# A value product by seven block products in a fused attention and feed-forward kernel

## The edit

In sub-blocks 1 to 15 the value product is split in two by tokens, by inner dimension and by outputs, and formed from seven block products with two token rows each, 14 products of 4 matmuls in place of 8 of 8. VectorE makes four sums of the input (`vsums`) and six additions (`vadd`) in each sub-block, ScalarE makes eight copies (`vcopy`), as before. Four combinations of the value weights are made once, in sub-block 0. ScalarE now also takes the rounding constant off and casts (`cast_unit`), so `ternary` loses its first operation on VectorE. Weight staging has two buffers instead of three; the abs sums lie in sub-blocks 1 to 4, the ternary ones in 5 to 13. The tile that is stored to `xmid` moves and shares its place with the sums, which therefore wait for that store. In sub-block 0 the masked scores come before the folds.

```diff
+def tern_unit(i, k):
+    u = 4 * (i - THETA_SUB - 2) + 2 + k
+    return u if 0 <= u < NUNIT else None
...
# TensorE
+            def vprod(P, i, r):
...
+                for kc in range(4):
+                    a = {1: xn[:, kc, tok], 2: xn[:, 4 + kc, tok], 4: xn[:, 4 + kc, x22],
+                         5: vop[:, 0, kc, tok], 6: vop[:, 1, kc, tok], 7: vop[:, 2, kc, tok],
+                         3: vop[:, 3, kc, tok]}[P]
+                    w = {1: wvs[:, kc, 0:SUB], 2: wvs[:, 4 + kc, 0:SUB], 3: wvs[:, 4 + kc, SUB:D],
+                         4: wvs[:, kc, SUB:D], 5: tw[0][:, kc, :], 6: tw[1][:, kc, :], 7: tw[2][:, kc, :]}[P]
+                    mm = e.matmul(bank[:], a, w, start=(P in (1, 2, 5) and kc == 0), stop=(kc == 3),
+                                  skip_group_check=True)
+                mm.then_inc(s_vp, 1)
...
-                for do in range(DC if i else 0):
...
-                    for kc in range(DC):
-                        mm = e.matmul(pb[do % 4][:], xn[:, kc, (do // 2) * 128:(do // 2 + 1) * 128],
-                                      wvs[:, kc, (do % 2) * 512:(do % 2 + 1) * 512],
-                                      start=(kc == 0), stop=(kc == DC - 1))
-                    mm.then_inc(s_v, 1)
+                if i >= 1:
+                    for P, r in V_ORDER[:13]:
+                        vprod(P, i, r)
+                    e.wait_ge(s_vo, 2 * i - 1)
# ScalarE
                 for do in range(DC):
                     e.wait_ge(s_p, 8 * i + do + 1)
                     e.copy(qs[:, do, :], pb[do % 4][:]).then_inc(s_pe, 1)
+                    if do == 1 and i >= 1 and i + 1 < nsub:
+                        squares1(i + 1)
+                    if do == 3 and aq[0] is not None:
                         abs_sum(aq[0])
+                    if do == 3 and t2 is not None:
+                        round_unit(t2)
...
+                    vcopy("1", i, 0)
...
+                    if t2 is not None:
+                        cast_unit(t2)
+                    vcopy("1", i, 1)
+                    vcopy("5", i, 0)
...
# VectorE
-                e.tensor_scalar(w[:, 0:4 * BL], stg[k % 3][:], ROUND, 1.0, ALU.subtract, ALU.min).then_inc(s_t0, 1)
-                e.wait_ge(s_t0, u + 1)
-                e.tensor_scalar(w[:, 0:4 * BL], w[:, 0:4 * BL], -1.0, None, ALU.max).then_inc(s_t1, 1)
+                e.wait_ge(s_cast, u + 1)
+                e.tensor_scalar(w[:, 0:4 * BL], w[:, 0:4 * BL], 1.0, -1.0, ALU.min, ALU.max).then_inc(s_t1, 1)
...
+                if i >= 1:
+                    vsums(i)
+                    if last:
+                        fquarter(0, 0)
+                    vadd("11", i, 0)
...
                     e.tensor_tensor(qs[:, dc, :], pv[dc % 2][:], gs[:, dc, :], ALU.mult).then_inc(s_go, 1)
...
+                    if i == 0 and dc in (1, 3):
+                        fold4(1, dc // 2)
+                    if i == 0 and dc in (2, 4):
+                        fold2(1, dc // 2 - 1)
+                    if dc == 1 and units[2] is not None:
+                        ternary(units[2])
+                    if dc == 6 and units[3] is not None:
+                        ternary(units[3])
+                    if last2:
+                        if dc == 0:
+                            fold_b(0, 0, 1)
+                            fold_c(0, 0, 1)
...
```

More of the change, by code:

```diff
@@ L27 @@
 BL = 512
-ABS_OF_SUB = {1: (0, 7), 2: (7, 14), 3: (14, 20), 4: (20, 26), 5: (26, 32)}
-TERN_PER_SUB = 4
-THETA_SUB = 5
+ABS_SUBS = (1, 2, 3, 4)
+THETA_SUB = 4
 ROUND = 12582912.0
+FST_DO = 4
 def abs_units(i):
[L36 to L41, removed]
+    return range(8 * (i - 1), 8 * i) if i in ABS_SUBS else range(0)
+def tern_unit(i, k):
+    u = 4 * (i - THETA_SUB - 2) + 2 + k
+    return u if 0 <= u < NUNIT else None
 def build_core_program(nsub=16):
@@ L105, in build_core_program @@
         s_wqk = [sem(f"s_wqk{c}") for c in range(4)]
-        s_stg = [sem(f"s_stg{j}") for j in range(3)]
+        s_stg = [sem(f"s_stg{j}") for j in range(2)]
+        s_tw = sem("s_tw")
+        s_vs = sem("s_vs")
+        s_vp = sem("s_vp")
+        V_ORDER = ((1, 0), (2, 0), (1, 1), (2, 1), (5, 0), (6, 0), (3, 0), (7, 0), (5, 1), (6, 1), (4, 0),
+                   (3, 1), (7, 1), (4, 1))
+        v_done = lambda i, P, r: 14 * (i - 1) + V_ORDER.index((P, r)) + 1
+        s_vc1 = sem("s_vc1")
+        s_vc5 = sem("s_vc5")
+        s_vcU = sem("s_vcU")
+        s_vo = sem("s_vo")
+        s_vd11 = sem("s_vd11")
+        s_vd12 = sem("s_vd12")
+        s_vd22 = sem("s_vd22")
         s_wst = [sem("s_wst0"), sem("s_wst1")]
@@ L242, in build_core_program @@
         wkn = bass.AP(prep, DC * D, [[38 * 512, 128], [D, DC], [1, D]])
-        stg = [at(f"stg{j}", [128, 2048], F32, 8 * j * KB) for j in range(3)]
+        stg = [at(f"stg{j}", [128, 2048], F32, 8 * j * KB) for j in range(2)]
         wt = [at(f"wt{j}", [128, 7 * BL], BF16, (24 + 7 * j) * KB) for j in (0, 1)]
         xb = at("xb", [128, DC, BLK], BF16, 0)
-        fsq = at("fsq", [128, DC, SUB], BF16, 16 * KB)
+        fsq = [at("fsq0", [128, DC, SUB], BF16, 54 * KB), at("fsq", [128, DC, SUB], BF16, 16 * KB)]
         mean = [at(f"mean{t}", [128, SUB], F32, (24 + 2 * t) * KB) for t in (0, 1)]
@@ L260, in build_core_program @@
         xr = [at("xr0", [128, 2, BLK], BF16, 195 * KB), at("xr1", [128, 2, BLK], BF16, 199 * KB)]
-        ffold = [at(f"ffold{k}", [128, SUB], BF16, (203 + k) * KB) for k in (0, 1)]
+        ffold = [[at(f"ffold{k}a", [128, SUB], BF16, (34 + k) * KB) for k in (0, 1)],
+                 [at(f"ffold{k}", [128, SUB], BF16, (203 + k) * KB) for k in (0, 1)]]
+        va = pv
+        vb = [psm, pb[0]]
+        vc = [stsq, pb[1]]
         wuo = [34 * KB] + [78 * KB + 3584 * j for j in range(4)] + [94 * KB + 3584 * j for j in (0, 1)]
@@ L313, in sync @@
                     e.wait_ge(s_w["wo"], 16)
-                    for k in range(3):
+                    for k in range(2):
                         load_unit(k)
@@ L322, in sync @@
                         load_wur(u)
-                    e.wait_ge(s_v, 8 * nsub)
+                    e.wait_ge(s_vp, 14 * (nsub - 1))
                     for u in (5, 6):
                         load_wur(u)
[L326 to L332, removed]
+                aq = list(abs_units(i))
+                for u in aq[:6]:
+                    load_unit(u + 2)
+                for k in (2, 3):
+                    u = tern_unit(i, k)
+                    if u is not None and u + 2 < NUNIT:
+                        load_unit(NUNIT + u + 2)
                 for c in range(4):
@@ L336, in sync @@
                         load_x(i + 2, c)
-                e.dma_start(cols(xmid, i), xmo[:]).then_inc(s_xm, 16)
-                for u in tq[3:]:
-                    if u + 3 < NUNIT:
-                        load_unit(NUNIT + u + 3)
+                    if c == 0 and len(aq) > 6:
+                        load_unit(aq[6] + 2)
+                    u = tern_unit(i + 1, 0)
+                    if c == 0 and u is not None and u + 2 < NUNIT:
+                        load_unit(NUNIT + u + 2)
+                e.dma_start(cols(xmid, i), xmo[:]).then_inc(s_xm, 16)
+                if len(aq) > 7:
+                    load_unit(aq[7] + 2)
+                u = tern_unit(i + 1, 1)
+                if u is not None and u + 2 < NUNIT:
+                    load_unit(NUNIT + u + 2)
             def free(u):
@@ L502, in tensor @@
                 mm.then_inc(s_amm, 1)
+            def vprod(P, i, r):
+                n = 2 * (i - 1) + r
+                xn = xns[i % 2]
+                tok = slice(128 * r, 128 * r + 128)
+                x22 = slice(256 + 128 * r, 384 + 128 * r)
+                bank = vb[r] if P == 2 else vc[r] if P in (5, 3) else va[r]
+                if P == 1:
+                    e.wait_ge(s_go, 8 * i)
+                elif P == 2:
+                    if r == 1:
+                        e.wait_ge(s_pe, 8 * i + 5)
+                    elif i == THETA_SUB + 1:
+                        e.wait_ge(s_theta, 4)
+                    elif i == nsub - 1:
+                        e.wait_ge(s_mean, 2)
+                        e.wait_ge(s_fmsq, 2)
+                elif P == 5:
+                    e.wait_ge(s_vs, 4 * (i - 1) + 2)
+                    if r == 1:
+                        e.wait_ge(s_pe, 8 * i + 6)
+                    elif i == nsub - 1:
+                        e.wait_ge(s_fvar, 2)
+                elif P == 6:
+                    e.wait_ge(s_vs, 4 * (i - 1) + 3)
+                    e.wait_ge(s_vc1, n + 1)
+                elif P == 3:
+                    e.wait_ge(s_vs, 4 * (i - 1) + 4)
+                    e.wait_ge(s_vc5, n + 1)
+                elif P == 7:
+                    e.wait_ge(s_vs, 4 * (i - 1) + 1)
+                    e.wait_ge(s_vcU, n + 1)
+                else:
+                    e.wait_ge(s_vd22, n + 1)
+                if i == 1 and P == 5 and r == 0:
+                    e.wait_ge(s_tw, 4)
+                for kc in range(4):
```

(274 more changed lines are left out.)

107 lines of the change are left out of this document (54 added, 53 removed).

## The computation

```python
def attn(x, W_q, W_k, W_v, W_g, W_o, log_decay):      # CHUNK = 32
    Q = x @ W_q.T;  K = x @ W_k.T;  V = x @ W_v.T
    S = einsum('bncd,bnkd->bnck', Qc, Kc) * mask       # decay mask in each chunk
    O = einsum('bnck,bnkd->bncd', S, Vc)
    return sigmoid(x @ W_g.T) * O @ W_o.T + x

def ffn(x, W1, b1, W2, b2):                            # weights made ternary
    h = gelu(einsum('bsd,fd->bsf', x, ternary(W1)) + b1)
    return einsum('bsf,df->bsd', h, ternary(W2)) + b2

# ternary(w): clip(round(w / mean(abs(w))), -1, 1)
x = x + attn(layernorm(x), ...)
x = x + ffn(layernorm(x), ...)                         # x: 32 x 2048 x 1024, f32
```

## Baseline

| | |
|---|---|
| time, median of 3 runs | 2580.51 us |
| profiled execution: its time, its span | 2579.56 us, 2578.0 us |
| TensorE matmuls busy | 2549.0 us (99%) |
| VectorE busy | 1663.5 us (65%) |
| ScalarE busy | 1258.7 us (49%) |
| chain that ended last | TensorE 96%, DMA 3%, VectorE 1% |
| granted TensorE clock, the slowest core's mean | 0.998 |

### Its profile

How to read it: one execution, slowest core, us unless ns; L and a number is a source line. 1 busy time by engine, 2 the same in 40 slices (tenths; PEclk the granted TensorE clock), 3 DMA queues, 4 the chain that set the end, 5 groups by cost and what they waited for, 6 DMA issues and landing times.

```text
span 2578.0 us, 41377 instructions; the slowest of 8 cores (2574.9 to 2578.0 us)
## 1 busy us (share of the span) xinstructions
PE 2549.0 (99%) x12508; PEld 1172.2 (45%) x12508; DVE 1663.5 (65%) x2297; ACT 1258.7 (49%) x1816; POOL 81.8 (3%) x122
## 2 busy tenths in 40 slices
PE   7899999999999999999999999999999999999999
PEld 3444444444444444444444444444444444444444
DVE  2554456777777785657657657667667667667544
ACT  3356554544444453553553653653653653653542
POOL 1000000000000000000000000000000000000000
PEclk9999999999999999999999999999999999999999
DMA  9655544554555423324324324324423423423322
GB/s 173 157 183 179 172 152 131 165 143 143 144 160 155 134 62 93 109 89 145 117 93 143 122 95 141 126 95 139 127 94 134 133 87 127 145 89 117 118 94 95
DMA packets 108870, 329.99 MB, mean 128 GB/s; under 512 B 8690, under 2 KB 25586, under 8 KB 100466
## 3 DMA queue, kind: packets, MB, share of 16 engines
q1 hardware_dynamic: 81426, 236.11, 28.2%
q0 software_dynamic: 27232, 91.23, 13.6%
HBM read 272.78 MB, written 65.01 MB: 131 GB/s over the span
## 4 chain that ended last, share of the span: by engine, by line
PE 96%; DMA 3%; DVE 1%; issue 0%; POOL 0%; ACT 0%; SPq 0%; DVEq 0%; ACTq 0%; POOLq 0%
PE pb L658 30%; PE pv L627 13%; PE pb L583 9%; PE psm L627 9%; PE stsq L627 9%; PE pb L557 8%; PE pb L531 8%; PE pb L518 8%; DMA xf<-x_t 1%; DMA prep<-wk_n 1%; PE pv L570 1%; PE pv L540 1%; DVE f L1008 0%; PE stsq L429 0%; PE psm L428 0%
## 5 line engine op out<-in xcount | busy, mean ns | idle before, releaser
L658 PE MATMUL pb<-hop,wur 128*128 128x512 bf16 x3576 | 786.3, 379 | 0.2 <-DVE acc L1355 0.2
L658 PEld LDWEIGHTS pb<-hop,wur 128*128 128x128 fp8e4 x3576 | 349.8, 98 | 422.8 <-issue 6.1
L627 PE MATMUL pv<-xop,wur 128*128 128x512 f16 x1536 | 386.2, 379 | 1.1 <-ACT h L912 0.2
L627 PE MATMUL psm<-xop,wur 128*128 128x512 f16 x1024 | 262.6, 379 | 0.2 <-ACT h L912 0.2
L627 PE MATMUL stsq<-xop,wur 128*128 128x512 f16 x1024 | 262.8, 379 | 0.0
L557 PE MATMUL pb<-xns,wgs 128*128 128x512 bf16 x1024 | 241.6, 382 | 0.0
L627 PEld LDWEIGHTS pv<-xop,wur 128*128 128x128 fp8e4 x1536 | 146.2, 97 | 189.1 <-issue 20.7
L583 PE MATMUL pb<-qs,wos 128*128 128x512 bf16 x1024 | 226.5, 379 | 0.1
L518 PE MATMUL pb<-xns,wa 128*128 128x512 bf16 x1024 | 223.8, 379 | 0.0
L531 PE MATMUL pb<-wvs,xns 128*128 128x512 bf16 x960 | 209.7, 379 | 0.0
L1317 DVE TENSOR_TENSOR hop<-hop,h 128x512 bf16<-128x512 bf16 x128 | 54.5, 426 | 220.3 <-ACT h L912 220.3
(11 more groups left out here) (167 smaller groups left out, 2936.3 us busy)
## 6 DMA issues: line engine op xcount, KB each, us to landing
wur<-wq SPq DMA_DIRECT2D x256, 448.0 KB, 3.4
stg<-wu_t SPq DMA_DIRECT2D x64, 1024.0 KB, 5.3
xf<-x_t SPq DMA_DIRECT2D x64, 512.0 KB, 4.5
out_t<-acc POOLq DMA_DIRECT2D x31, 1024.0 KB, 5.9
xmid<-xmo SPq DMA_DIRECT2D x16, 1024.0 KB, 9.4
xr<-xmid POOLq DMA_DIRECT2D x32, 512.0 KB, 6.1
wq<-wt POOLq DMA_DIRECT2D x32, 448.0 KB, 4.9
xb<-xmid POOLq DMA_DIRECT2D x7, 2048.0 KB, 21.0
```

What stands on the lines that cost most here:

```text
L627: mm = e.matmul(bank[:], w[:, OP[P], kc, :], xop[:, OP[P], kc, :], start=(P in (1, 2, 5) and kc == 0), stop=(kc == 3), skip_group_check=True)
L658: mm = e.matmul(bank[:], wur[unit_2(q, k // 4) % RING][:, OP[P], k % 4, :], hop[:, k, OP[P], :], start=(P in (1, 2, 5) and k == 0), stop=( ...
```

## Forecast, written ahead of the run

TensorE was taken to set the pace in attention, so only waits it meets cost time. 2580.5 - 26.2 - 3 + 19 + 8 + 2 = about 2580, put at 2577 us for overlapping waits; range 2559 to 2596.

## Timing with the edit

Run time went up by 1.6%.

| | before | after |
|---|---|---|
| median of 5 runs | 2580.51 us | 2630.75 us |
| ratio of comparable runs | | 1.0155, 95% interval 1.0117 to 1.0193 |
| profiled run, slowest core | 2578.0 us | 2612.9 us (core 6) |
| profiled run, core 1 | 2574.9 us | 2600.1 us |

The medians hold runs in which one die's clock lay lower; the ratio leaves them out. The prediction was 2577 us, at most 2596 us.

The account below looks back on a forecast made before the run.

Parts of the forecast that it names:

- The seven products save 26 us: Value product, sub-blocks 1 to 15: 64 matmuls fall to 56 in each, 0.218 us per matmul, -26.2 us.
- Scores ahead of the folds in sub-block 0 give a net 3 us: Sub-block 0: TensorE's 6.3 us wait for masked scores goes, folds delay the output product about 3 us; net -3.
- A ternary operation ahead of the last gate product: Sub-blocks 5 to 12: VectorE's ternary delays the output product's eighth operand, TensorE waits 2.4 us each time; +19 us.
- The feed-forward preparation in the last two sub-blocks costs 8 us: Last two sub-blocks: preparation goes between value sums and gate products, 1.2 us an operation; estimated at +8 us.
- The squares may wait for a late input: Second projection copy: squares waiting for input hold ScalarE's copies 0 to 1.7 us a sub-block; +2 us with abs stage.
- the stated way to a slower kernel: Squares wait for late input in all 14 sub-blocks at 1.7 us, abs stage adds 4 us; about 2600 us.
- waits that overlap: Some of the added waits may overlap, so the forecast was put slightly below the sum of about 2580, at 2577 us.

## Looking back

### Why the prediction was wrong

The forecast was about no change, 2577 us with a range of 2559 to 2596 us; the kernel became slower by 1.55% (1.17 to 1.93%). **The main cause is the place of three operations in the order of two engines, VectorE and ScalarE, and not the seven block products.** Moving a ternary operation, the squares of the next input and an abs sum by a few steps, with all their work kept, took the kernel from 1.0155 of the old time to 0.9956. The figures of stretches below are those of core 1, whose mean granted clock was 0.997 before and after; its span grew by 25.2 us.

- *The seven products save 26 us.* Right in kind, a little too high: a value stretch fell from 15.60 to 14.05 us where it ran through, 23.3 us for 15 sub-blocks.
- *Scores ahead of the folds in sub-block 0 give a net 3 us.* The sub-block fell from 53.8 to 48.6 us, 5.2 us. A wait of 4.1 us went, and with it some 2.5 us (an estimate from their durations) that the matmuls behind it had lost at a lower granted clock (0.80 from 80 to 90 us, 0.89 from 90 to 103 us); the new wait for the folds was 1.5 us and not 3. The sign was right, but the clock was not in the sum.
- *A ternary operation ahead of the last gate product makes TensorE wait 2.4 us in eight sub-blocks, 19 us.* Right: the wait is 2.41 us in the trace, and the output stretch of seven of these sub-blocks took 16.51 us where 13.98 us had been. With that operation two gate products earlier, the output stretches fell by 23.9 us, and the kernel took 1.0043 of the old time.
- *The feed-forward preparation in the last two sub-blocks costs 8 us.* About right, though it was an estimate: they took 3.3 us more in all, although the product saved 3.1 us in them, so the waits cost some 6 us.
- *The squares may wait for a late input, 2 us in all with the abs stage (the sums of the absolute feed-forward weights).* This is the step that failed. The mechanism had been named and was the stated way to a slower kernel, but its term was mis-sized by more than ten times. The squares waited for the input in all 14 sub-blocks, 37.1 us in total and up to 4.1 us at once; a part reached TensorE, whose projection grew from 207.2 to 220.8 us, 13.6 us. With the squares three copies later the projection was back at 207.2 us. The abs stage cost another 10.7 us in the value stretches of sub-blocks 1 to 4: a load into one of the two staging buffers (there had been three) starts only when an abs sum has freed it, so the third abs sum waited for its weights, up to 2.8 us, ahead of a copy that the value product needed. Of the 10.7 us some 1.7 us were a lower clock after the longest of these waits (0.78 from 194.2 to 202.0 us). With the third abs sum behind the copies 10.5 us of value stretch were gone; no run gave the third buffer back. The output product of sub-block 4, which waits for the scale that is made of the abs sums, took 1.8 us more than the one of sub-block 5 that had done so before. Together this is about 26 us in place of 2.
- *What was left out.* The clock. One of the eight output products that waited 2.4 us took 18.06 us and not 16.51 us. Core 1 had two falls of the clock from 130 us on, core 6 seven, and the slowest core sets the time: in the profiled run core 7 had a mean clock of 0.999 and took 2601.9 us, core 6 had 0.993 and took 2612.9 us.

On core 1 these terms add up. The products and sub-block 0 saved 28.5 us; the eight output products cost 20.2 us and 1.6 us of clock, the preparation 6.4 us, the squares and the abs stage outside the last two sub-blocks 25.5 us; the net is the 25.2 us that it took longer. So nothing was gained by waits that overlap, for which the forecast had taken off 3 us. Its own way to a slower kernel, 1.7 us in each of 14 sub-blocks and 4 us for the abs stage, adds up to 2606 us and not to the 2600 us that it gave, and either lay outside its range.

The reason for the failed term was a median. The old kernel's input landed in 4.5 us in the median of all its parts. But the squares need the last of four parts, and that one was slower and late in the old kernel already (median us from issue to landing on core 1, 14 sub-blocks each):

| part | 1 | 2 | 3 | 4 |
|---|---|---|---|---|
| before | 3.6 | 4.4 | 3.6 | 5.6 |
| after | 3.8 | 6.4 | 3.9 | 5.8 |

In the old kernel the last part was issued 1.0 us after the projection's start and landed 5.8 to 7.1 us after it, while the second copy of the projection, behind which the squares were put, ended at 4.3 us. An estimate from these landings is a wait of some 2.4 us in each sub-block, 34 us in all, close to the 37.1 us that came. TensorE did not meet the first 1.7 us of each: in sub-block 9 a wait of 3.05 us made the projection 1.32 us longer. So the same estimate gives 10 us of the projection's 13.6 us. With 4.5 us for the last part the wait would have been some 1.3 us, and TensorE would have met none of it; so the term came out small. The rise of the median to 5.9 us is not the cause: it comes from the parts issued behind a 1 MB staging load, the second above all, and these landed before the last part.

The Trainium skill, "PSUM — Partial Sum Buffer", section "Engine vs sequencer instructions", calls the queues of ScalarE and VectorE strict FIFO. The trace agrees: copies whose bank was full stood behind squares that waited 3.05 us for a load, and the last gate product stood 2.5 us behind ternary work that nothing hurried.

### What to carry to other kernels

When TensorE is busy 99% of the time, work saved on it is worth no more than the order of its helpers allows: for every moved operation, write down when its input lands and when the next product in the same queue is needed, and take the landing of the last part that it needs rather than the median of all parts. An operation that may wait for a load belongs behind the copies that free TensorE's banks. Move one operation at a time to find which wait belongs to which, and then all together, since the gains need not add: on core 1 they were 14.1, 4.2 and 9.1 us alone, and 38.3 us together.

### What the hardware showed beside

A short wait can cost more than its length. Two output stretches of core 1 in the kernel after, sub-blocks 8 and 9, both with the same wait of 2.4 us for the last gate product (stretch, length, PE, PEld, DVE, ACT and POOL busy, granted clock, DMA share, GB/s):

```profile
588.50:605.00 16.50, 14.09 (x68) 6.13 (x66) 14.91 (x17) 11.51 (x9) 0.53 (x1) 1.00 0.47 144
650.30:668.30 18.00, 15.60 (x67) 6.63 (x65) 15.10 (x17) 11.42 (x9) 0.53 (x1) 0.91 0.51 157
```

In the second the mean granted clock is 0.91: for a part of the stretch it was at 1.2 GHz instead of 2.4 GHz, and the same matmuls took 1.5 us more. The Trainium skill, "TensorE: Matmul & The Clock Gate", section "HAM oscillation — how this bites in real kernels", describes a kernel whose clock falls over and over with its waits for loads. The second row agrees that a wait can bring a fall; here it was a wait for VectorE, and one of eight on this core did. Which of the equal waits come with a fall differed between cores and runs, and why was not tried: with the squares moved alone, core 1 had six such stretches of eight instead of one. With all three operations moved its mean clock was 1.000.

The staging load delays the part of the input that is issued right behind it. On core 1 in the kernel after, the second part took 5.6 to 8.7 us in the eleven sub-blocks with a staging load ahead of it and 4.5 to 5.0 us in the three without. On core 6 the third part was slower too, 5.9 us in the median against 3.9 us before. No run moved that load alone.
